# Two graph layers over a dense 8192 x 8192 matrix: every second tile of the matrix loaded from ScalarE's DMA queue

## What was changed

ScalarE issues the loads of the odd steps from 5 on, SyncE those of all others. ScalarE sends the load of step t + 3 right behind its rounding of step t, after a wait for `a_lo` of step t - 1. The tiles, their buffers and the work of the engines on them are the same.

```diff
+    def from_act(t):
+        return t > RAW and t % 2 == 1 and t < COUNT
...
             for t, (_, row, col) in enumerate(STEPS):
                 if 0 < t < NB:
                     load_x(t)
+                if from_act(t):
+                    continue
                 if t >= RAW:
                     sp.wait_ge(s_lo, t - RAW + 1)
                 n = t % RAW
...
+            def load_tile(t):
+                _, row, col = STEPS[t]
+                n = t % RAW
+                act.wait_ge(s_lo, t - RAW + 1)
+                act.dma_start(raw[:, n * TILE:(n + 1) * TILE], tiles[row * NB + col, :, :]).then_inc(s_raw[n], 16)
...
             for t in range(1, COUNT + 9):
                 if t < COUNT:
                     round_tile(t)
+                if from_act(t + RAW - 1):
+                    load_tile(t + RAW - 1)
                 if t + 1 < NB:
                     round_z(t + 1)
```

## The computation

```python
def reference(x, adj, W0, b0, W1, b1):
    # layer 0
    neigh = adj @ x
    y = x @ W0[:, :128].T + neigh @ W0[:, 128:].T + b0
    x = layernorm(x + y)
    # layer 1
    A_t = adj + eye(8192)
    D = A_t.sum(axis=1)
    D_inv = where(D > 0, D ** -0.5, 0)
    A_norm = D_inv[:, None] * A_t * D_inv[None, :]
    return layernorm(x + relu(A_norm @ (x @ W1.T + b1)))
```

## Where the time went without the edit

| what | value |
|---|---|
| median of 3 runs | 1481.78 us (1479.81 to 1482.12) |
| the profiled execution | 1486.94 us, span 1485.1 us |
| TensorE busy (matmuls) | 1463.1 us, 99% of the span |
| VectorE busy | 1076.3 us, 72% |
| ScalarE busy | 879.0 us, 59% |
| loads of tiles | 415 of 1024 KB from SyncE's queue, 6.3 us median from issue to landing |
| HBM traffic | 317 GB/s over the span |

### Profiler output for the unedited kernel

How to read it: one execution, slowest core, us unless ns; L and a number is a source line. 1 busy time by engine, 2 the same in 40 slices (tenths; PEclk the granted TensorE clock), 3 DMA queues, 4 the chain that set the end, 5 groups by cost and what they waited for, 6 DMA issues and landing times.

```text
span 1485.1 us, 16505 instructions
## 1 busy us (share of the span) xinstructions
PE 1463.1 (99%) x6508; PEld 1194.8 (80%) x6508; DVE 1076.3 (72%) x921; ACT 879.0 (59%) x620; POOL 270.2 (18%) x266
## 2 busy tenths in 40 slices
PE   9999999999999999999999999999999999999987
PEld 7877788888888888888888888888888888778875
DVE  6888887778686757666575756755755755799987
ACT  5666775656565546455464544544544544688875
POOL 0022210202020202020020200200200231344544
PEclk9999999999999999999999999999999999999999
DMA  9999999889898979788797887887887899999984
GB/s 358 359 357 358 378 383 347 329 318 353 306 356 308 344 262 336 273 272 343 262 344 263 296 289 262 294 290 262 292 282 265 298 393 331 333 358 386 372 328 178
DMA packets 74077, 472.16 MB, mean 318 GB/s; under 512 B 8992, under 2 KB 9632, under 8 KB 20880
## 3 DMA queue, kind: packets, MB, share of 16 engines
q1 hardware_dynamic: 63328, 440.76, 80.8%
q0 software_dynamic: 10672, 30.35, 6.5%
HBM read 452.99 MB, written 17.83 MB: 317 GB/s over the span
## 4 chain that ended last, share of the span: by engine, by line
PE 79%; DMA 8%; DVE 7%; ACT 3%; issue 2%; SPq 0%; POOL 0%; DVEq 0%; ACTq 0%
PE acc L676 27%; PE acc L682 14%; PE own L676 13%; PE late L676 12%; DMA raw<-tiles 8%; PE own L682 7%; PE late L682 6%; DVE a_lo L376 5%; ACT a_hi L233 3%; PE acc L690 1%; DVE stats L392 1%; PE late L712 0%; PE ps_tr L698 0%; PE late L669 0%; DVE mean_var L395 0%
## 5 line engine op out<-in xcount | busy, mean ns | idle before, releaser
L376 DVE TENSOR_TENSOR a_lo<-raw,a_hi 128x2048 fp32r<-128x2048 f32 x415 | 947.2, 2288 | 386.6 <-ACT a_hi L233 384.9
L233 ACT ACTIVATE a_hi<-raw 128x2048 fp32r<-128x2048 f32 x415 | 795.8, 1918 | 564.2 <-PE own L676 248.9
L676 PE MATMUL acc<-a_hi,z_lo 128*128 128x512 f32 x1020 | 403.9, 396 | 0.6 <-ACT a_hi L233 0.5
L676 PE MATMUL acc<-a_hi,z_hi 128*128 128x512 f32 x1020 | 397.5, 390 | 0.0
L682 PE MATMUL acc<-a_lo,z_hi 128*128 128x512 f32 x1024 | 276.9, 392 | 2.5 <-DVE a_lo L376 2.5
L682 PEld LDWEIGHTS acc<-a_lo,z_hi 128*128 128x128 f32 x1024 | 190.2, 188 | 49.1 <-DVE a_lo L376 10.5
L676 PEld LDWEIGHTS acc<-a_hi,z_lo 128*128 128x128 f32 x1020 | 191.5, 188 | 43.2 <-issue 2.5
L676 PEld LDWEIGHTS acc<-a_hi,z_hi 128*128 128x128 f32 x1020 | 191.6, 188 | 40.8 <-issue 1.9
L676 PE MATMUL own<-a_hi,g_lo 128*128 128x512 f32 x464 | 181.8, 392 | 0.1
L676 PE MATMUL own<-a_hi,g_hi 128*128 128x512 f32 x464 | 181.1, 390 | 0.0
L676 PE MATMUL late<-a_hi,g_lo 128*128 128x512 f32 x384 | 152.8, 398 | 0.0
(11 more groups left out here) (133 smaller groups left out, 838.6 us busy)
## 6 DMA issues: line engine op xcount, KB each, us to landing
raw<-tiles SPq DMA_DIRECT2D x415, 1024.0 KB, 6.3
low_spill<-raw POOLq DMA_DIRECT2D x24, 256.0 KB, 6.1
wide<-x_t POOLq DMA_DIRECT2D x16, 256.0 KB, 5.7
x_spill<-x POOLq DMA_DIRECT2D x16, 256.0 KB, 5.6
z_lo<-low_spill POOLq DMA_DIRECT2D x16, 256.0 KB, 7.5
z_hi<-x_spill POOLq DMA_DIRECT2D x15, 256.0 KB, 7.1
low_spill<-low_own POOLq DMA_DIRECT2D x12, 256.0 KB, 6.0
out<-h POOLq DMA_DIRECT2D x5, 256.0 KB, 6.2
```

What stands on the lines that cost most here:

```text
L233: nc.scalar.activation(a_hi[:, t % 2, :, :], raw[:, n * TILE:(n + 1) * TILE].rearrange("p (c m) -> p c m", c=KC), ACT.Copy).then_inc(s_hi, 1)
L376: nc.vector.tensor_tensor(a_lo[:, t % 2, :, :], raw[:, n * TILE:(n + 1) * TILE].rearrange("p (c m) -> p c m", c=KC), a_hi[:, t % 2, :, :]. ...
L676: done = nc.tensor.matmul(bank[:, :], part[:, c, :], a_hi[:, t % 2, c, :], start=first and c == 0 and part is lo, stop=False)
```

## A guess before measuring

The prediction took TensorE to set the end, with the DMA engines also near full in 20:190 and 1320:1440 us. Its terms summed as 1481.8 + 2 (late issues) - 1 (overlapping queues) = about 1483 us, range 1476 to 1491.

## Measured

The edit cost 0.89% of the run time.

The kernel became slower: 1496.15 us median of 4 runs (1492.69 to 1501.23) against 1481.95 us (4 runs, 1479.81 to 1482.43), a ratio of 1.0089 with a 95% interval of 1.007 to 1.0108. That is 14.2 us by the medians. The profiled executions lie closer together, 1494.94 against 1486.94 us, so the two traces show 8 us of it.

A forecast was written before the change was run, and what follows sets the result against it.

The forecast's parts named there:

- What bounds the kernel: Whole span: TensorE sets the end, DMA engines 97% and 96% busy in 20:190 and 1320:1440; better load order returns about 7 us.
- The issue itself comes up to one rounding (1.92 us) later than now: Moved loads in ScalarE's queue: issued up to 1.92 us later than SyncE, which sent each once a_lo was ready; hidden mid-kernel.
- 68 us more in ScalarE's queue are off the path: ScalarE's queue: 206 issues at 328 ns cost 68 us more, busy time 59% becomes 64% of the span, off the path.
- So the engines stay fed; I put the loss there at 0 to 3 us: Two stretches near the DMA limit: one or two other loads still under way at issue, so loss 0 to 3 us.
- Two queues that overlap may give back 1 or 2 us: TensorE's and ScalarE's waits: two overlapping queues may give back 1 or 2 us; entered the sum as minus 1.

## Looking back

### Why the prediction was wrong

The forecast was 1483 us, no change worth measuring, with 1476 to 1491 as its range; the kernel took 1496.15 us against 1481.95.

**Main cause.** Every second load of a tile on a second hardware queue made the kernel 0.89% slower, and the cause is that two queues with loads in flight share the same DMA engines in the stages where these engines are the limit: a load that is needed next lands late. With every load from step 17 on issued by ScalarE, and so one queue for them, the kernel took 1485.36 us beside 1483.41 (0.14% slower, 0.01 to 0.28), although ScalarE then issues 399 loads and not 206. With every load of a tile from step 5 on it took 1487.95 us beside 1481.78 (0.36%), 3.1 us of it in one wait for a load of x that had stayed on SyncE's queue. With the second queue for every second tile in steps 5 to 63 alone it is 0.32% slower, and with that from step 64 on alone 0.42%. What costs is the second queue beside the first, not the engine that issues. Whether the load lands late because another's packets go first or because the rate falls a little is taken up below.

**What bounds the kernel: right.** The forecast put the sensitive places in the first rows and the last stage, where TensorE and the DMA engines are both near full, and none in between. The two profiled executions, 1494.94 us after and 1486.94 us before, differ by 8 us, and TensorE had lost 7.4 us of them between 20 and 190 us; the kernel with the second queue from step 64 on lost its 8 us in the last stage.

**"The issue itself comes up to one rounding (1.92 us) later than now": wrong.** ScalarE's queue sends the load while the rounding ahead of it still runs: issued at 142.97 us inside a rounding of 142.37 to 144.28. Over all 206 loads the issue came 0.15 us after the a_lo it waits for on average, at most 0.97 us. The loads first became late at landing, not at issue.

**"68 us more in ScalarE's queue are off the path": right but for a rest.** One issue costs 334 ns there, and 399 of them came to about 2 us in the time. A new wait of 12.2 us, relus that stand behind an issue waiting for VectorE, does little: with the 399 issues it was still 9.2 us.

**"So the engines stay fed; I put the loss there at 0 to 3 us": the step that failed.** This term of the sum, which entered it as 2 us, measured 14.2 us by the medians. The engines were still fed where the loss arose (busy for 1.01 of their time while ScalarE waited for the tile of step 45); what the step left out is whose packets they move. Before, no tile's first engine was done more than 0.66 us ahead of the last engine of the tile before it. With two queues the tiles of steps 4 and 5 shared the engines: the first, issued within 0.3 us of its time before, landed 1.2 us later, and the second, which could not be used earlier, 1.1 us sooner. At step 45 parts of the next tile were done 2.3 us before its own last part, and ScalarE waited 3.68 us. Overlaps of more than 1 us, among the 410 pairs of neighbouring tiles from step 5 on: none before and none with all tiles from step 5 on ScalarE's queue, 3 with all from step 17 on, 3 with the second queue in steps 5 to 63 alone, 16 with it from step 64 on alone, 11 in the changed kernel. One queue can show such an overlap too, but with two in use to the end it is several times as frequent. A load of x was late as well: it landed at 26.61 us in place of 24.73, and TensorE waited 1.3 us for it. The Trainium skill, in DMA: Bandwidth & Descriptors, section Queues, rings and completion order, says that each DMA engine takes its queues in turn, packet by packet. The exchange of steps 4 and 5 agrees with that.

The loss does not stay with the one tile. A tile that lands late is rounded late and leaves its buffer late, so the load of the tile four steps on, which takes the same buffer, is issued late too (that of step 49 at 164.32 us in place of 157.61), and the engines run dry behind it. Stretches around that wait, three of the changed kernel and then the first two of before:

```profile
150.00:160.00 10.00, 9.74 (x40) 7.17 (x40) 6.63 (x3) 3.84 (x2) 0.00 (x0) 1.00 1.01 391
160.00:170.00 10.00, 7.98 (x28) 6.42 (x29) 6.79 (x3) 7.08 (x4) 0.00 (x0) 0.83 0.77 279
170.00:180.00 10.00, 10.00 (x46) 7.88 (x45) 7.74 (x9) 7.26 (x6) 0.00 (x0) 1.00 0.95 365
```

```profile
150.00:160.00 10.00, 9.49 (x39) 6.77 (x38) 7.36 (x4) 7.45 (x4) 0.00 (x0) 1.00 0.98 375
160.00:170.00 10.00, 10.00 (x45) 7.89 (x45) 7.88 (x5) 7.03 (x6) 0.00 (x0) 1.00 1.00 397
```

While ScalarE waits the DMA engines are full (1.01); then their share falls to 0.77. TensorE's granted clock falls to a mean of 0.83 after its idle time:

```profile
162.02 0.65 PE L689 MATMUL acc<-a_hi,z_lo 128*128 128x512 f32 x1 [2.06 <-ACT a_hi L238]
```

It had been idle for 2.06 us, and part of these 10 us is at the lower of its two levels; that is 0.17 x 10 = 1.7 us lost, an estimate from this row. TensorE uses up a tile in 2.7 us here (12 matmuls of 0.225), and the engines take about as long to bring one (2.8 us for 1.05 MB at 379 GB/s, an estimate from the rows of before), so there is no slack to catch up with. From step 50 on the kernel was 7.8 us behind, and at step 150 still.

**"Two queues that overlap may give back 1 or 2 us": wrong.** The two queues took 80.6% of the engines' time together, one alone 80.8%, and no kernel with two queues was faster by its median than the one before. The same page of the Trainium skill, section Issuing engines are not separate DMA queues, says that loads of all issuing engines run on the same 16 DMA engines. The trace agrees.

**What stays open** is how much of the loss is order and how much is rate. Bytes for the engines' busy time were 349 / 0.94 = 371 GB/s between 20 and 190 us of the change and 368 / 0.97 = 379 before it; between 1320 and 1440 us, with two queues from step 64 on, 347 / 0.94 = 369 beside 361 / 0.96 = 376 with all loads from step 17 on in one. That is 2% less, and 2% of a stretch of 170 us that the engines limit is 3 to 4 us, about half of what it lost (an estimate from these rows). But with the second queue in steps 5 to 63 alone the first 190 us showed no such drop, and the kernel was still 0.32% slower. That kernel, and then the kernel before:

```profile
0.00:190.00 190.00, 181.37 (x829) 144.56 (x830) 150.62 (x139) 124.42 (x87) 28.83 (x30) 1.00 0.94 357
```

```profile
0.00:190.00 190.00, 183.92 (x842) 146.84 (x843) 153.38 (x144) 126.73 (x88) 31.41 (x31) 1.00 0.96 363
```

357 / 0.94 is 380 GB/s, beside 363 / 0.96 = 378, and yet 13 matmuls, 2.9 us, are missing. TensorE waited 2.5 us for one load of x there, which took 16.4 us to land in place of 13.3 while ScalarE's queue brought a tile. So a lower rate is not the whole of it. The experiment meant to part the two, each tile in two halves on both queues, took 1755.72 us because loads of 64 partitions are slow in themselves (1842.82 us with both halves from one queue), and settled nothing.

### What to carry to other kernels

Where the DMA engines are near their limit and loads are used in a fixed order, keep them in one queue: here a second queue added no DMA time, and it let a later load take time from the one that was waited for. Moving the whole stream to another engine's queue was nearly free (0.14%) as long as no other load that was needed soon stayed behind on the first queue (0.36% with x there); splitting it was not (0.89%). Before counting on "off the path", ask of each load not only when it is issued but what shares the engines with it until it lands. And one trace shows where one execution lost its time: two kernels with the same code in the last stage lost little and 8 us there.

### What was not expected of the hardware

- ScalarE's queue sends a DMA while the activation ahead of it in the program still runs (issued 0.60 us into a rounding of 1.91 us).
- A 1 MB load split into two of 64 partitions, with packets of 8 KB still, cut the mean DMA rate from 318 GB/s to 256 GB/s from one queue and 270 GB/s from two, and the kernel went from 1482 to 1843 and 1756 us.
- Moving 30 of 415 loads to the second queue, all in the first four rows, already costs 0.32%.
